# Attention and FP4 feed-forward layer: rounding operand in PSUM, rotating banks shared by more products, first 1/sqrt from a ScalarE root

### Which function is being tuned?

```python
xn = layernorm(x)                        # x: (2, 1024, 128), f32
q, k, v = relu(xn @ Wq + bq), relu(xn @ Wk + bk), relu(xn @ Wv + bv)
e = q @ k.T / sqrt(128) - 10000 * causal # per batch
attn = softmax(e)
a = relu((attn @ v) @ Wo + bo)
fp4(t): per block of 16, scale = max(max|t| / 6, 1e-12);
        round |t| / scale to {0, .5, 1, 1.5, 2, 3, 4, 6}, put back sign and scale
g = fp4(xn) @ fp4(w_gate).T              # w_gate, w_up: (352, 128)
u = fp4(xn) @ fp4(w_up).T
f = fp4(silu(g) * u) @ fp4(w_down).T     # w_down: (128, 352)
out = x + a + f
```

### What was edited?

The magic operand goes to one PSUM bank (`magic_bank`, f32r) that all quantisations share in a fixed order. `wide` is gone; vo and down products take their turn in the three rotating banks, and VectorE counts those it has emptied with a semaphore of its own. The first four tiles' 1/sqrt starts from a ScalarE square root and one Newton step, with both function tables loaded early; VectorE normalises tiles 0 and 1. The causal mask is added in one product instead of two. Block maxima of weights and h are written with a gap after every group. Bias loads move from ScalarE's queue to SyncE's, the later x chunks load behind the weights, the check of the score bound moves to the head, warm-up is 36 products (6 more follow later) instead of 50, and the step orders of all engines are new.

```diff
-WARM_UP = 50
+ROOT_STEPS = 5
+WARM_UP = 36
-NEG_HIGH, NEG_LOW = -9984.0, -16.0
+MASKED = -9984.0
...
     fills = [
-        ("xnT", 0), ("qT", 0), ("kT", 0), ("vT", 0), ("xnT", 1), ("wgT", 0), ("qT", 1), ("wuT", 0), ("pT0", 0),
...
+        ("gram", 0), ("xnT", 0), ("bound", 0), ("vT", 0), ("qT", 0), ("kT", 0), ("vo", 0), ("wgT", 0), ("pT0", 0),
...
-    wide_fills = [
...
+    copied_fills = [key for key in fills if key[0] not in ("vo", "down")]
+    added_fills = [key for key in fills if key[0] in ("vo", "down")]
+    magics = [
+        ("w", 0), ("w", 1), ("w", 2), ("x", 0), ("x", 1), ("x", 2), ("h", 0), ("h", 1), ("h", 2), ("x", 3),
...
+    act_norms = [2, 3, 4, 5, 6, 7, 8, 9, 10, 11, 12, 13, 14, 15]
+    dve_norms = [0, 1]
...
-        wide = ctx.enter_context(nc.psum_tensor("wide", [P, 512], F32))
+        magic_bank = ctx.enter_context(nc.psum_tensor("magic_bank", [P, 512], F32R))
...
-                        [h_magic[:, i % 2, :] for i in range(tiles)], [h_round[:, i % 2, :] for i in range(tiles)],
+                        [magic_bank[:, :inner] for i in range(tiles)], [h_round[:, i % 2, :] for i in range(tiles)],
...
+            load_x(0)
+            load_x(1)
+            sp.dma_start(wq_sb[:, :], wq).then_inc(attn_weights_loaded["qT"], 16)
...
+            load_bias(bq_col, bq)
...
+            load_x(2)
             sp.dma_start(wo_sb[:, :], wo).then_inc(wo_loaded, 16)
+            load_x(3)
...
         def _(act):
-            for t, b in ((bq_col, bq), (bk_col, bk), (bv_col, bv)):
-                act.dma_start(t[:, :], b.rearrange("(p o) -> p o", o=1)).then_inc(bias_loaded, 16)
...
             def magic(q, j):
                 act.wait_ge(q.normed_done, j + 1)
-                if q is h_quant and j >= 2:
-                    act.wait_ge(q.rounded_done, j - 1)
+                n = magic_place[(q.kind, j)]
+                if n >= 1:
+                    kind, k = magics[n - 1]
+                    act.wait_ge({"w": w_quant, "x": x_quant, "h": h_quant}[kind].rounded_done, k + 1)
                 act.activation(q.magic[j], q.norm[j], ACT.Abs, scale=SHIFT).then_inc(q.magic_done, 1)
...
+            def take_root(n):
+                first, last = spans[n]
+                act.wait_ge(eps_ready, 1)
+                act.wait_ge(aggregated, last)
+                act.activation(root[:, first:last], mean_var[:, first:last, 1], ACT.Sqrt, bias=eps_col[:, :],
+                               scale=1.0).then_inc(root_done, 1)
...
+                if n in root_spans:
+                    first_guess, better = rstd[:, 0, cols], rstd[:, 1, cols]
+                    if k == 1:
+                        dve.wait_ge(root_done, root_spans.index(n) + 1)
+                        step = dve.reciprocal(first_guess, root[:, cols])
...
-                dve.scalar_tensor_tensor(q.rounded[j], q.magic[j], LEAST, q.norm[j], ALU.max,
+                dve.scalar_tensor_tensor(q.rounded[j], q.magic[j].bitcast(F32), LEAST, q.norm[j], ALU.max,
                                          ALU.add).then_inc(q.sum_done, 1)
...
-                dve.tensor_tensor(x_ffn[:, j, :], wide[:, :d], x_sb[:, j, :], ALU.add).then_inc(wide_copied, 1)
+                dve.tensor_tensor(x_ffn[:, j, :], shared[n % 3][:, :d], x_sb[:, j, :], ALU.add).then_inc(bank_added, 1)
...
                 if n >= 3:
-                    after(bank_copied, n - 2)
+                    last = fills[n - 3]
+                    if last in copy_place:
+                        copied(last)
+                    else:
+                        added(last)
...
-                pe.matmul(diagonal, ident_bf[:, :], mask[:, 0, :], start=False, stop=False)
-                pe.matmul(diagonal, ident_bf[:, :], mask[:, 1, :], start=False, stop=True).then_inc(scores_done, 1)
+                pe.matmul(diagonal, ident_bf[:, :], mask[:, :], start=False, stop=True).then_inc(scores_done, 1)
```

More of the change, by code:

```diff
@@ L80, in layer_kernel, with span_of, rstd_steps_of @@
     fills = [
[10 rows of a table removed]
[12 rows of a table added]
     ]
     place = {key: n for n, key in enumerate(fills)}
[L95 to L105 removed]
+    copied_fills = [key for key in fills if key[0] not in ("vo", "down")]
+    copy_place = {key: n for n, key in enumerate(copied_fills)}
+    added_fills = [key for key in fills if key[0] in ("vo", "down")]
+    add_place = {key: n for n, key in enumerate(added_fills)}
+    magics = [
+        ("w", 0), ("w", 1), ("w", 2), ("x", 0), ("x", 1), ("x", 2), ("h", 0), ("h", 1), ("h", 2), ("x", 3),
+        ("h", 3), ("h", 4), ("h", 5), ("h", 6), ("h", 7), ("h", 8), ("h", 9), ("h", 10), ("h", 11), ("h", 12),
+        ("h", 13), ("h", 14), ("h", 15),
+    ]
+    magic_place = {key: n for n, key in enumerate(magics)}
+    highs = [("kT", 0), ("wgT", 0), ("wuT", 0), ("qT", 1), ("kT", 1), ("qT", 2), ("kT", 2), ("qT", 3), ("kT", 3)]
+    lows = [("k", 0), ("q", 1), ("k", 1), ("q", 2), ("k", 2), ("q", 3), ("k", 3)]
+    pool_lows = []
     xq_lows = [c for c in range(chunks) if (c + 1) * PER_CHUNK > split_ffn_from]
[L109 removed]
+    pool_outs = [0, 1, 2, 3, 4, 5, 6, 7, 8, 11, 13, 12, 10, 9, 14, 15]
     dve_outs = []
[L111 removed]
+    out_order = [0, 1, 2, 3, 4, 5, 6, 7, 8, 11, 13, 12, 10, 9, 14, 15]
+    spans = [(0, 4), (4, 8), (8, 16)]
+    def span_of(t):
+        return [first <= t < last for first, last in spans].index(True)
+    root_spans = [0]
+    def rstd_steps_of(n):
+        return ROOT_STEPS if n in root_spans else RSTD_STEPS
+    act_norms = [2, 3, 4, 5, 6, 7, 8, 9, 10, 11, 12, 13, 14, 15]
+    dve_norms = [0, 1]
     with ExitStack() as ctx:
@@ L150, in layer_kernel @@
         newton = sb("newton", [P, 2, tiles])
+        root = sb("root", [P, tiles])
+        eps_col = sb("eps_col", [P, 1])
+        no_use = sb("no_use", [P, 1])
         xn = sb("xn", [P, tiles * d])
@@ L203, in layer_kernel @@
         aggregated = sem("aggregated")
-        rstd_steps = [sem(f"rstd_steps{n}") for n in range(3)]
+        rstd_steps = [sem(f"rstd_steps{n}") for n in range(len(spans))]
         xn_done = sem("xn_done")
+        dve_xn_done = sem("dve_xn_done")
         rstd_done = sem("rstd_done")
+        eps_ready = sem("eps_ready")
+        root_done = sem("root_done")
+        table_loaded = sem("table_loaded")
         scores_done = sem("scores_done")
@@ L239, in layer_kernel, with __init__ @@
         class Quant:
-            def __init__(self, kind, src, norm, magic, rounded, q, stat, factor):
+            def __init__(self, kind, src, norm, magic, rounded, q, stat, factor, groups):
                 self.src, self.norm, self.magic, self.rounded, self.q, self.stat = src, norm, magic, rounded, q, stat
                 self.factor = factor
+                self.kind = kind
+                self.groups = groups
                 self.amax_done = sem(f"{kind}_amax_done")
@@ L252, in __init__, with normed @@
                 self.quantised_done = sem(f"{kind}_quantised_done")
+        def normed(engine, c):
+            own = range(c * PER_CHUNK, (c + 1) * PER_CHUNK)
+            by_act = [act_norms.index(t) + 1 for t in own if t in act_norms]
+            by_dve = [dve_norms.index(t) + 1 for t in own if t in dve_norms]
+            if by_act:
+                engine.wait_ge(xn_done, max(by_act))
+            if by_dve:
+                engine.wait_ge(dve_xn_done, max(by_dve))
         def by_block(ap):
@@ L299, in _, with load_x, load_bias @@
         def _(sp):
-            for c in range(chunks):
+            def load_x(c):
                 sp.dma_start(x_sb[:, c * PER_CHUNK:(c + 1) * PER_CHUNK, :],
                              x_rows[:, c * PER_CHUNK:(c + 1) * PER_CHUNK, :]).then_inc(x_loaded[c], 16)
-            for kind, t, w in (("qT", wq_sb, wq), ("kT", wk_sb, wk), ("vT", wv_sb, wv)):
-                sp.dma_start(t[:, :], w).then_inc(attn_weights_loaded[kind], 16)
+            def load_bias(t, b):
+                sp.dma_start(t[:, :], b.rearrange("(p o) -> p o", o=1)).then_inc(bias_loaded, 16)
+            load_x(0)
+            load_x(1)
+            sp.dma_start(wq_sb[:, :], wq).then_inc(attn_weights_loaded["qT"], 16)
+            sp.dma_start(wk_sb[:, :], wk).then_inc(attn_weights_loaded["kT"], 16)
+            sp.dma_start(wv_sb[:, :], wv).then_inc(attn_weights_loaded["vT"], 16)
+            load_bias(bq_col, bq)
+            load_bias(bk_col, bk)
+            load_bias(bv_col, bv)
+            load_x(2)
             sp.dma_start(wo_sb[:, :], wo).then_inc(wo_loaded, 16)
+            load_x(3)
             sp.dma_start(bo_all[:, :], bo.rearrange("(o n) -> o n", o=1).to_broadcast([P, d])).then_inc(bo_loaded, 16)
@@ L321, in _ @@
             pool.memset(ident_bf[:, :], 0.0).then_inc(cleared, 1)
-            pool.memset(mask[:, :, :], 0.0).then_inc(cleared, 1)
+            pool.memset(mask[:, :], 0.0).then_inc(cleared, 1)
             pool.wait_ge(cleared, 5)
@@ L353, in _ @@
                                    pattern=[[-1, P]], channel_multiplier=1).then_inc(constants_ready, 1)
```

(121 more changed lines are left out.)

241 lines of the change are left out of this document (118 added, 123 removed), and 20 rows, old and new, of the table fills.

### What does the profiler show before the change?

One profiled execution on the slowest core, in us unless ns is written; L12 is line 12 of the kernel. 1 busy time (PEld: TensorE's weight loads), 2 busy tenths in 40 slices (PEclk: granted clock), 3 DMA queues, 4 the chain that ended last, 5 costly groups with the idle time before them and its releaser, 6 DMA issues.

```text
span 123.5 us, 2270 instructions
## 1 busy us (share of the span) xinstructions
PE 105.5 (85%) x706; PEld 87.1 (71%) x706; DVE 103.0 (83%) x303; ACT 78.9 (64%) x186; POOL 60.1 (49%) x87
## 2 busy tenths in 40 slices
PE   0995699998767989899988587989999999999960
PEld 0683338566655756688877447989989899999960
DVE  0459788999977999999999999999999998786300
ACT  0314789993969796828757395844929784577440
POOL 6001475737420663527738664686765252264250
PEclk9999859999999999999999999999999999999999
DMA  1890000000000000000000000000100000000021
GB/s 49 215 336 21 3 0 0 0 5 0 3 0 0 0 0 0 5 0 0 0 24 5 24 0 21 21 21 3 46 23 21 0 0 5 3 0 21 21 64 50
DMA packets 6493, 3.12 MB, mean 25 GB/s; under 512 B 912, under 2 KB 6480, under 8 KB 6480
## 3 DMA queue, kind: packets, MB, share of 16 engines
q1 hardware_dynamic: 5136, 2.43, 6.8%
q10 hardware_dynamic: 1344, 0.54, 1.6%
HBM read 1.92 MB, written 1.05 MB: 24 GB/s over the span
## 4 chain that ended last, share of the span: by engine, by line
DVE 41%; PE 28%; ACT 8%; issue 8%; DMA 4%; POOL 4%; ACTq 2%; POOLq 0%; DVEq 0%
PE shared L916 6%; PE shared L820 5%; PE wide L931 5%; DMA w_raw<-in_L_ffn_w_gate_dram 4%; DVE neg_max L666 4%; ACT xn L457 4%; DVE h_round L626 4%; DVE h_round L631 3%; DVE h_sb L705 3%; PE shared L851 3%; DVE x_norm L626 2%; DVE gated L698 2%; DVE x_norm L631 2%; DVE h_stat L564 2%; DVE v_wo L678 2%
## 5 line engine op out<-in xcount | busy, mean ns | idle before, releaser
L916 PE MATMUL shared<-v_wo,p_T 128*128 128x128 f32 x144 | 19.2, 279 | 1.4 <-ACT p_T L434 1.4
L363 POOL TENSOR_TENSOR h_norm<-h_sb,h_stat 128x352 f32<-128x352 f32 x15 | 13.5, 900 | 14.2 <-DVE h_stat L619 14.2
L916 PEld LDWEIGHTS shared<-v_wo,p_T 128*128 128x128 f32 x144 | 17.4, 191 | 2.5 <-ACT p_T L434 2.3
L371 POOL TENSOR_TENSOR h_q<-h_round,h_stat 128x352 f32<-128x352 f32 x15 | 12.8, 854 | 11.8 <-DVE h_round L631 6.3
L492 ACT ACTIVATE p_sb<-scores,neg_max 128x128 f32<-128x128 f32 (+7 forms) x16 | 11.9, 741 | 3.7 <-DVE neg_max L666 3.6
L931 PE MATMUL wide<-w_T,h_T 128*128 128x128 f32 (+1 forms) x96 | 13.6, 278 | 0.0
L440 ACT ACTIVATE h_magic<-h_norm 128x352 bf16<-128x352 f32 x16 | 8.0, 498 | 8.7 <-POOL h_norm L363 8.2
L377 POOL TENSOR_TENSOR z_sb<-z_sb,x_ffn 128x128 f32<-128x128 f32 x16 | 8.6, 539 | 8.7 <-DVE x_ffn L671 6.7
L434 ACT ACTIVATE p_T<-shared 128x512 f32<-128x512 f32 (+3 forms) x24 | 11.7, 491 | 1.6 <-PE shared L820 1.6
L666 DVE TENSOR_REDUCE neg_max<-scores 128x1 f32<-128x128 f32 (+7 forms) x16 | 11.8, 738 | 0.8 <-PE scores L886 0.8
L820 PE MATMUL shared<-ident,p_sb 128*128 128x128 f32 x72 | 11.6, 274 | 0.6 <-ACT z_sb L434 0.6
(11 more groups left out here) (126 smaller groups left out, 290.6 us busy)
## 6 DMA issues: line engine op xcount, KB each, us to landing
x_sb<-in_L_attn_x_dram SPq DMA_DIRECT2D x4, 256.0 KB, 4.9
out_dram<-z_sb SPq DMA_DIRECT2D x16, 64.0 KB, 1.5
w_raw<-in_L_ffn_w_down_dram ACTq DMA_DIRECT2D x1, 176.0 KB, 5.5
w_raw<-in_L_ffn_w_gate_dram ACTq DMA_DIRECT2D x1, 128.0 KB, 5.6
w_raw<-in_L_ffn_w_up_dram ACTq DMA_DIRECT2D x1, 128.0 KB, 5.6
wq_sb<-in_L_attn_Wq_dram SPq DMA_DIRECT2D x1, 64.0 KB, 5.8
wk_sb<-in_L_attn_Wk_dram SPq DMA_DIRECT2D x1, 64.0 KB, 5.4
wv_sb<-in_L_attn_Wv_dram SPq DMA_DIRECT2D x1, 64.0 KB, 5.5
```

The source lines that it names most:

```text
L363: pool.tensor_tensor(by_block(q.norm[j]), by_block(q.src[j]), spread(q.stat[j][2], n), ALU.mult).then_inc(q.normed_done, 1)
L371: pool.tensor_tensor(by_block(q.q[j]), by_block(q.rounded[j]), spread(q.stat[j][3], n), ALU.mult).then_inc(q.quantised_done, 1)
L916: mm = pe.matmul(z_bank[:, :d], p_T[:, p % 2, k * P:(k + 1) * P], v_wo[:, order[p] // per_batch * per_batch + k, :], start=(k == 0), stop= ...
```

### How long did it take before?

| | before |
|---|---|
| median of 3 runs | 125.35 us |
| profiled execution | 125.32 us, span 123.5 us |
| TensorE busy | 105.5 us (85%), 706 matmuls |
| VectorE busy | 103.0 us (83%), 303 instructions |
| ScalarE busy | 78.9 us (64%) |
| GpSimd busy | 60.1 us (49%) |
| chain that ended last | VectorE 41%, TensorE 28%, ScalarE 8%, issue 8% of the span |

### What happened to the run time?

The kernel now needs 11.9% less time.

| | before | after |
|---|---|---|
| median | 125.45 us (4 runs, 124.82 to 125.86) | 110.34 us (4 runs, 110.13 to 111.11) |
| profiled span | 123.5 us | 108.6 us |
| TensorE busy | 105.5 us, 706 matmuls | 98.7 us, 682 matmuls |
| VectorE busy | 103.0 us | 89.6 us |
| ScalarE, GpSimd busy | 78.9, 60.1 us | 80.0, 55.6 us |

The ratio is 0.881, 95% interval 0.8752 to 0.8869: 15.1 us faster, where 7.1 us were forecast.

A forecast was written before the change was run, and what follows sets the result against it. The prediction took VectorE to bound the kernel. From 125.35 us it took about 4 us (half of 7.9 us of rounding work) and 3 us for the head, giving 118.3 us, with a range of 113.8 to 122.3 us.

The forecast's parts named there:

- the head: Start of the kernel, up to the first normalised tile at 11.05 us: that tile about 3 us earlier, counted as 3 us.
- the shared rotation: Three rotating banks also wait for VectorE's value and down adds; with one magic bank, 9.6 us of stalls could give 128 us.
- the rounding operand: Moved to PSUM: 5.1 us from sixteen h tiles, about 2.8 us from x chunks and weights; 7.9 us of VectorE work.
- VectorE bounds the kernel before: From 40 to 60 us VectorE is busy 20.00 of 20 us, while TensorE still has 1.36 us free.
- TensorE becomes the limit as VectorE shrinks: TensorE, already full near the end (10.00 of 10 us from 100 to 110 us), keeps part of the gain from arriving.
- of which half arrives: Of the 7.9 us of VectorE work saved on rounding operations, half was counted, about 4 us.
- The mask products: One dropped per score product, at most 0.22 us each, up to 3.5 us of TensorE work; nothing further counted for them.
- One magic bank: One PSUM bank for the rounding operand chains ScalarE's next magic to VectorE's last subtraction; turn-taking could stall 0.6 us per h tile.

### Why was the prediction wrong: the shared rotation was a gain, not a cost, and the rest of the new kernel gave more than its head?

The prediction said 118.3 us, in a range of 113.8 to 122.3 us; 110.34 us was measured, against 125.45 before. The forecast gave the change 7 us, and it brought 15.1 us.

**The main cause.** The gain of 15.1 us has three parts. The forecast priced the smallest of them, the rounding operand, and of the largest only the head. With the new step orders, loads, root, gaps in the block maxima and single mask product, but the rounding operand in SBUF and value and down products in their own single bank, the kernel took 118.1 us: 7.4 us below the kernel before. Letting these products take turns in the three rotating banks brought it to 113.2 us, 4.8 us more. Moving the rounding operand to PSUM brought it to 110.3 us, 2.9 us more. In the old orders the same rotation was harmful: alone it took the kernel to 134.4 us, 8.6 us over the kernel before (6.9 us at an equal granted clock), and with the PSUM operand to 131.1 us. So the rotation pays only together with the new orders; the two give 12.2 of 15.1 us, where the orders and the small edits without the rotation give 7.4 us.

The 7.4 us are not shown to be those of the orders alone. VectorE, which had no gap from 40 to 60 us in the kernel before, was busy 103.0 us there and 96.0 us in the kernel with the operand in SBUF and the single bank: 7.0 us less without the PSUM operand. One piece of it is the first scaling of h's block maxima, in the kernel before and in that one:

```profile
L610 DVE TENSOR_SCALAR h_stat<-h_stat 128x22 f32<-128x22 f32 x16 | 4.2, 265 | 0.0
```

```profile
L718 DVE TENSOR_SCALAR h_stat<-h_amax 128x22 f32<-128x22 f32 x16 | 2.7, 167 | 0.0
```

No run took the lighter VectorE and the new orders apart.

Why orders and rotation work as a pair is seen in TensorE's waits. The kernel before:

```profile
PE gate L829 <- DVE h_sb L705: 4.3, 6, 1.4
PE wide L860 <- POOL mask L355: 2.8, 1, 2.8
PE shared L820 <- ACT xn L457: 2.7, 2, 1.9
```

The kernel after, whose largest waits of TensorE all lie in the head or are below 1 us:

```profile
PE gate L975 <- POOL mask L417: 2.5, 1, 2.5
PE shared L935 <- ACT xn L543: 1.1, 1, 1.1
PE shared L935 <- POOL x_norm L433: 0.9, 1, 0.9
```

The gate product's wait for VectorE's h (4.3 us in six places) is gone, TensorE had no gap between 40 and 100 us, and with the rotation back to one bank a wait of 4.6 us for VectorE's additions appears in the same orders.

Point by point:

- *VectorE bounds the kernel before, and TensorE becomes the limit as VectorE shrinks.* It held: VectorE was 20.00 of 20 us busy from 40 to 60 us before and 18.04 after, while TensorE went from 18.64 to 20.00 and is 84% of the chain that ended last. That TensorE now sets the pace is read from this; no run shows it.
- *The rounding operations fall from 625 and 695 ns to 502 ns, 7.9 us in all, of which half arrives.* The operations fell to 518 and 505 ns, near what was said. With the operand alone put back to SBUF VectorE was busy 5.9 us longer, and 2.9 us of that, again half, arrived. The size was off by a quarter, because the mean in SBUF differs with the orders around it: in the new orders the same SBUF forms took 667 and 571 ns. That half would arrive was assumed without a row, and came true by luck.
- *The head gives 3 us.* At the first transposes it gave 2.4 us in the profiled execution, 12.75 to 10.37 us, and 2.9 to 3.3 us in the traces of three other kernels with the same head, so 3 us was about right there. Not in the sum was the clock: from 10 to 20 us it was granted at 0.83 before and 1.00 after. At the lower level the three first projections ran from 14.18 to 18.69 us before, and from 11.80 to 14.62 us after, 1.7 us less. Less than that seems to reach the end: executions of the kernel before with a mean clock of 0.993 and 0.994 took 124.88 and 124.77 us, 0.8 to 1.0 us below the medians on their chips. The root was worth 0.2 to 1.0 us by the executions at full clock (110.52 and 111.35 us without it); how much the earlier w_gate load gives was not tried.
- *The mask products are up to 3.5 us of TensorE's time, but nothing is given for them.* Giving nothing was right, the 3.5 us were not: issuing each product twice took 110.48 us, and their starts are 0.06 us apart, so the price is 1.0 us. The 0.22 us of the profile is a duration that overlaps its neighbour's. The Trainium skill, "TensorE: Matmul & The Clock Gate", section "Back-to-back issue gap", gives 134 cycles for the gap of an isolated matmul of 128 columns, by estimate 56 ns at 2.4 GHz, and about 81 ns in a sustained stream of weight loads and matmuls. The trace agrees with the first, 0.06 us from start to start.
- *One magic bank chains ScalarE to VectorE's last subtraction.* Not in the new orders: ScalarE's waits before the operand, 4.1 us, are all for GpSimd's normalised tile. In the old orders with the operand in PSUM it was so, 4.5 us of waits.
- *The three rotating banks now also wait for VectorE's adds.* **This is the step that failed,** with the one in the next point. It was named as a cost, and the sum had no term for it. In the old orders it is a cost (10.6 us of TensorE's waits for VectorE's additions with the rotation alone). In the new ones the rotation gave 4.8 us, since the old bank for these products was a single one, in which each product waits for the addition before it, and the new order of TensorE sets down products closer together than that bank allows.
- *The step orders, the loads and the smaller edits outside the head* had no term in the sum either. With the head they gave 7.4 us, where 3 us stood for the head alone. The trace of the kernel before had this row, with TensorE idle 3.4 us beside a VectorE that was busy 19.76 of 20 us:

```profile
60.00:80.00 20.00, 16.57 (x118) 14.23 (x118) 19.76 (x44) 13.13 (x30) 12.43 (x15) 1.00 0.05 15
```

In the kernel after TensorE has no idle time in the same stretch, and VectorE was busy 19.19 us.

Open stays how the 7.4 us split. In the trace of the kernel with the operand in SBUF and the single bank the first three projections ended at 14.14 us, 4.5 us earlier than before; 2.9 us would be left for what comes behind them. That is an estimate from two traces, and not all of the 4.5 us need reach the end. New orders and the 7.0 us of VectorE's work share the rest in a proportion that no run shows.

### What carries over to other kernels?

Where a change renames buffers and rewrites orders at once, do not price the buffers in the old orders: the same rotation took 4.8 us off in the new orders and added 8.6 us in the old. Ask of a buffer that one engine fills and another empties how many there are, and whether two fills stand close to each other; with a single one TensorE stood 5.3 us in six places here. Add up the busy time of the engine that bounds the kernel over all the edits, the small ones too: of the 13.4 us that VectorE was relieved of, 7.5 us had nothing to do with the operand that was priced. And read a matmul's price in a full row from the starts of its neighbours, not from its duration.

### What did the runs show of the hardware?

The time of the rounding operation varies widely with both tensors in SBUF and hardly at all with one of them in PSUM. From the instructions of the tile h_round in the kernel before, then of h_round in the kernel after with the operand alone put back to SBUF, then of magic_bank in the kernel after (ns, least/median/most):

```profile
L626 DVE SCALAR_TENSOR_TENSOR h_round<-h_magic,h_norm x16: 453/524/1162, 43.1 to 110.6; 128x352 f32<-128x352 bf16 x16
L631 DVE SCALAR_TENSOR_TENSOR h_round<-h_magic,h_round x16: 453/525/1627, 43.7 to 111.2; 128x352 f32<-128x352 bf16 x16
```

```profile
L732 DVE SCALAR_TENSOR_TENSOR h_round<-h_magic,h_norm x16: 511/590/1394, 45.9 to 102.9; 128x352 f32<-128x352 bf16 x16
L737 DVE SCALAR_TENSOR_TENSOR h_round<-h_magic,h_round x16: 453/511/952, 46.9 to 103.6; 128x352 f32<-128x352 bf16 x16
```

```profile
L731 DVE SCALAR_TENSOR_TENSOR h_round<-magic_bank,h_norm x16: 512/516/525, 44.4 to 99.9; 128x352 f32<-128x352 f32 x16
L736 DVE SCALAR_TENSOR_TENSOR h_round<-magic_bank,h_round x16: 460/515/520, 45.3 to 100.6; 128x352 f32<-128x352 f32 x16
```

With both operands in SBUF the shortest took 453 ns and the longest 1627 ns; with one in PSUM none was over 525 ns. GpSimd's h_norm on the other side went from 900 ns before to 853 ns with the operand put back and 815 ns after. The Trainium skill, "SBUF — State Buffer", section "SBUF: two separate sides", says that a VectorE operation with two SBUF inputs and a GpSimd operation that reads SBUF exclude each other at a shared pair of ports. The spread in these traces agrees; no run here took GpSimd's work away to prove it.

The granted clock fell behind idle stretches of TensorE, but not behind each of them. In the kernel before TensorE idled 1.90 us before the first transposes, and the clock was then 0.50 from 16 to 18 us:

```profile
16.00:18.00 2.00, 2.00 (x3) 0.67 (x2) 1.57 (x3) 1.43 (x3) 1.92 (x2) 0.50 0.00 0
```

It idled 1.10 us there in the kernel after and the clock stayed at 1.00. Without the root it idled 2.01 us, the clock was 0.50 from 12 to 18 us, and executions with a mean clock between 0.964 and 1.00 differed by up to 3.6 us. With the rotation alone in the old orders TensorE did nothing from 60 to 62 us and the clock was 0.50 from 64 to 66 us; it was busy 0.05 us from 70 to 72 us, and there the clock stayed at 1.00.
